# A fused DLRM tower on one core: new order of work at the chunk borders, the fetched rows split in three pieces, and a reordered start and tail

**Profiler page.** How to read it: one execution, slowest core, us unless ns; L and a number is a source line. 1 busy time by engine, 2 the same in 40 slices (tenths; PEclk the granted TensorE clock), 3 DMA queues, 4 the chain that set the end, 5 groups by cost and what they waited for, 6 DMA issues and landing times.

```text
span 234.6 us, 4541 instructions
## 1 busy us (share of the span) xinstructions
PE 214.4 (91%) x1601; PEld 167.7 (71%) x1601; DVE 161.9 (69%) x331; ACT 156.2 (67%) x302; POOL 117.9 (50%) x119
## 2 busy tenths in 40 slices
PE   4487998999889989997999999998999999999896
PEld 4477565677479756775676788885676888887895
DVE  3999899899645698998687773694968664543101
ACT  3996888789763577988668776597749575544101
POOL 4777777777777777778777777740000000000000
PEclk9979999999999999999999999999999999999999
DMA  4991079130000000000000000000000000000000
GB/s 130 248 288 17 11 211 287 47 99 7 6 10 7 10 7 7 9 7 4 7 10 7 7 10 6 7 4 3 0 1 3 1 0 3 0 3 0 0 3 0
DMA packets 8362, 8.72 MB, mean 37 GB/s; under 512 B 3095, under 2 KB 5948, under 8 KB 8340
## 3 DMA queue, kind: packets, MB, share of 16 engines
q1 hardware_dynamic: 4660, 7.48, 11.4%
q0 software_dynamic: 3680, 0.95, 4.3%
HBM read 8.42 MB, written 0.00 MB: 36 GB/s over the span
## 4 chain that ended last, share of the span: by engine, by line
PE 63%; ACT 13%; DVE 12%; issue 7%; DMA 4%; SPq 0%; ACTq 0%; DVEq 0%
PE turn_bank L519 15%; PE g_bank L497 7%; PE x_bank L463 7%; PE pair_bank L441 7%; PE x_bank L466 5%; PE x_bank L465 5%; ACT prod_hi L1001 5%; PE turn_bank L557 3%; DMA touch<-touches 3%; ACT prod L996 3%; PE turn_bank L530 2%; DVE prod_hi L837 2%; PE x_bank L475 2%; DVE prod_lo L837 2%; DVE onehot L765 1%
## 5 line engine op out<-in xcount | busy, mean ns | idle before, releaser
L416 POOL DMA_INDIRECT emb<-tbl,ids_sb x115 | 117.7, 1024 | 37.2 <-issue 34.7
L996 ACT ACTIVATE prod<-pair_bank 128x512 f32<-128x512 f32 (+1 forms) x112 | 66.0, 599 | 45.5 <-PE pair_bank L441 40.5
L463 PE MATMUL x_bank<-prod_hi,pair_w_hi 128*128 128x512 f32 (+1 forms) x112 | 63.0, 563 | 4.4 <-DVE later_looked L790 1.6
L837 DVE TENSOR_TENSOR prod_lo<-prod,prod_hi 128x512 fp32r<-128x512 f32 x96 | 65.0, 687 | 2.2
L441 PE MATMUL pair_bank<-x,sel 117*128 117x512 bf16 (+1 forms) x112 | 42.5, 384 | 0.2 <-ACT prod L996 0.2
L519 PE MATMUL turn_bank<-g_sb,w_sb 128*128 128x128 f32 x312 | 40.9, 279 | 1.3 <-DVE g_sb L857 0.7
L519 PEld LDWEIGHTS turn_bank<-g_sb,w_sb 128*128 128x128 f32 x312 | 38.5, 192 | 4.4 <-ACT g_sb L1023 1.7
L1001 ACT ACTIVATE prod_hi<-prod 128x512 fp32r<-128x512 f32 x64 | 40.1, 626 | 0.1
L466 PE MATMUL x_bank<-prod_hi,pair_w_lo 128*128 128x512 f32 x96 | 38.1, 396 | 0.0
L465 PE MATMUL x_bank<-prod_lo,pair_w_hi 128*128 128x512 f32 x96 | 37.9, 395 | 0.0
L827 DVE CAST prod_hi<-prod 128x512 fp32r<-128x512 f32 x48 | 20.7, 431 | 22.0 <-ACT prod L996 21.8
(11 more groups left out here) (137 smaller groups left out, 228.8 us busy)
## 6 DMA issues: line engine op xcount, KB each, us to landing
emb<-tbl,ids_sb POOLq DMA_INDIRECT x115, 2.3
tab<-small SPq DMA_DIRECT2D x2, 560.0 KB
wt<-w_top SPq DMA_DIRECT2D x2, 512.0 KB
tab<-small SPq DMA_DIRECT2D x1, 504.0 KB
wa<-pair_w_a SPq DMA_DIRECT2D x1, 448.0 KB, 5.7
wb<-pair_w_b SPq DMA_DIRECT2D x1, 448.0 KB, 6.2
wtd<-w_dense SPq DMA_DIRECT2D x1, 256.0 KB
dense_sb<-dense_t SPq DMA_DIRECT2D x1, 256.0 KB
```

Of the source, the lines that this page charges most:

```text
L416: pool.indirect_dma_start(out=emb[:, at:at + D], out_offset=None, in_=tables[f], in_offset=bass.IndirectOffsetOnAxis(ap=ids_sb[:, c * M + ...
L463: mm = pe.matmul(x1_banks[k % 2][:, :], pair_w_hi[p, t, :], hi(n), start=(t == 0), stop=(t == FULL))
L837: dve.tensor_tensor(lo(n), prod[rows, n % RING, :], prod_hi[rows, n % RING2, :], ALU.subtract).then_inc(lo_done, 1)
L996: act.activation(prod[0:ROWS[t], n % RING, :], pair_bank[n % 2][0:ROWS[t], :], ACT.Square).then_inc(sq_done, 1)
```

**Timings so far.**

| what | value |
|---|---|
| median of 3 runs | 237.59 us (237.53 to 238.8) |
| the profiled execution's own time | 236.46 us |
| its span | 234.6 us |
| PE / DVE / ACT / POOL busy | 214.4 / 161.9 / 156.2 / 117.9 us |
| mean granted TensorE clock | 0.993 |
| first border: PE busy in 66 to 69 us | 2.32 of 3.00 us |
| chunk 0's `layer2`: PE busy in 69 to 78.5 us | 9.50 of 9.50 us |
| chunk 1, PE busy in 87.5 to 106.4 us | 18.83 of 18.90 us |
| chunks 2 and 3, PE busy in 113 to 132 and 163 to 181 us | 17.95 of 19.00 and 17.29 of 18.00 us |
| tail: PE busy in 217 to 234.6 us | 14.93 of 17.60 us |

**Task.**

```python
def cross(x0, W0, W1):                      # x0: 512 x 39 x 16
    xk, outs = x0, []
    for W in (W0, W1):                      # each to 128 rows
        Wr = W.reshape(39, xk.shape[1], 128)
        xk = jnp.einsum('bid,bjd,ijh->bhd', x0, xk, Wr)
        outs.append(xk)
    return jnp.sum(jnp.concatenate(outs, axis=1), axis=-1)   # 512 x 256

e = jnp.stack([tbl_f[ids[:, f]] for f in range(39)], axis=1)
h = jnp.concatenate([cross(e, W0, W1), dense_ctx], axis=1)   # 512 x 272
h = jnp.maximum(h @ W_top1 + b_top1, 0.0)                    # 512
h = jnp.maximum(h @ W_top2 + b_top2, 0.0)                    # 256
y = h @ W_top3                                               # 1
```

**Change tried.** It has five parts.

- The rows of chunks 1 to 3 are split in pieces of 20, 12 and 7 fields, at tiles 1, 4 and 6 of the block before the border, instead of 32 and 7 fields at tiles 4 and 6.
- At the first border, TensorE begins the new chunk's pair sums ahead of `layer2`, does 13 of the 39 steps of `layer2` there and the other 26 in nine tiles of chunk 1, three to a tile. Four of chunk 2's one-hot rows move from chunk 1's first tiles to VectorE's queue just before this border.
- At the other borders the order of `layer1`, `round_hi` and `take_lo` around the transposes is another, and in the looked-up chunks the pick of looked-up rows comes ahead of the tile's rounding on both engines.
- The first MLP layer's bias moves into the dense product as one more row, and its eight small VectorE instructions become two wide ones, one tile earlier.
- Two of four dense products move ahead of chunk 0's transposes, into other banks; the tail's last contractions move ahead of the small products between them and the last `layer2`.

```diff
@@ -42,12 +42,12 @@
 LAG1 = 4
-LATE = (1, 2, 3)
-END = 32
+CUTS = (0, 20, 32, 39)
+
+SEAMS = (1,)
+SPLIT_AT = (1, 4, 6)
 TURNS = ((0, 5), (5, 11), (11, 16))
-
-SEAM = 1
 G_AT = (3, 6)
 MO = M + 1
...
@@ -169,7 +168,7 @@
         h2_banks = ([turn_bank] * M2, [turn_bank, g_bank[0]])
         y_bank = (turn_bank, g_bank[1])
-        dense_bank = [x1_banks[0], x1_banks[1], g_bank[0], g_bank[1]]
+        dense_bank = [g_bank[0], g_bank[1], x1_banks[1], turn_bank]
         id_bank = [turn_bank, x1_banks[0], g_bank[1], misc_bank]
         later_id_bank = [g_bank[0], x1_banks[1]]
...
@@ -265,22 +263,25 @@
         def pieces(c):
-            return c + len(PIECES) + sum(late <= c for late in LATE)
+            return len(PIECES) + c * len(SPLIT_AT)
         def wait_whole(eng, c, f1):
             if LOOKED[c]:
                 eng.wait_ge(words_done, lookups(c) if c or f1 == M else sum(f + w <= f1 for f, w, _ in SETS))
-            if c in LATE:
-                eng.wait_ge(gathered[c], 16 * (END - first_gathered(c)))
-                if f1 == M:
-                    eng.wait_ge(gathered_end[c], 16 * (M - END))
+            if c:
+                for p in range(len(SPLIT_AT)):
+                    if CUTS[p + 1] <= f1:
+                        eng.wait_ge(gathered[c][p], 16 * (CUTS[p + 1] - max(CUTS[p], first_gathered(c))))
             elif f1 == M:
-                eng.wait_ge(gathered[c], gathers(c))
+                eng.wait_ge(gathered[0][0], gathers(0))
         def piece(c, f1):
-            return [end for _, end in PIECES].index(f1) + 1 if c == 0 else pieces(c) - (f1 < M)
+            return pieces(c - 1) + CUTS.index(f1) if c else [end for _, end in PIECES].index(f1) + 1
+
+        def piece_of(c, f):
+            return [f < end for end in CUTS[1:]].index(True) if c else 0
         def rows_before(n):
@@ -335,6 +336,10 @@
                     turn_banks(c)[part][0:P3, 0:(d1 - d0) * CH // 2].bitcast(BF16).rearrange(
                         "p (d g b) -> p d g b", g=NB * NG * 2, b=QB))
+        def ended(k):
+
+            return (k + 1) % NB == 0 and (k + 1) // NB in SEAMS
+
         def block_rows(k):
             return x3[:, k // NB % 2, k % NB * NG * 2:(k % NB + 1) * NG * 2, :, :].rearrange("p g d b -> p (g d b)")
@@ -355,7 +360,7 @@
         def g_out(k, pair, half):
             if k == K - 1 and pair == 1:
-                return turned_x1(k)[:, 0:2 * QC] if half else turn_bank[:, 512 - 2 * QC:512]
+                return (turned_x1(k) if half else misc_bank)[:, 0:2 * QC]
             return g_bank[half][:, 0:2 * QC]
         def g_bank_cols(k, pair, half):
...
@@ -416,7 +420,7 @@
                     pool.indirect_dma_start(
                         out=emb[:, at:at + D], out_offset=None, in_=tables[f],
                         in_offset=bass.IndirectOffsetOnAxis(ap=ids_sb[:, c * M + f:c * M + f + 1], axis=0),
-                    ).then_inc(gathered_end[c] if c in LATE and f >= END else gathered[c], 16)
+                    ).then_inc(gathered[c][piece_of(c, f)], 16)
         @block.tensor
         def _(pe):
@@ -456,6 +460,8 @@
                 if t == 0:
                     wait(pe, x1_done, k - 1)
+                    if k == 1:
+                        pe.wait_ge(dense_act, 2)
                     c, j = divmod(k, NB)
                     if j in (1, 2) and c + 1 < NCH and LOOKED[c + 1]:
                         pe.wait_ge(picked, picks(c + 1, j - 1))
@@ -477,15 +483,14 @@
             def contract_d(k, pair):
-                if k == 0:
-                    pe.wait_ge(dense_act, 2)
+                if k == 0 and pair == 0:
+                    pe.wait_ge(dense_dve, 2)
                 if pair == 0:
                     pe.wait_ge(x1_done, k + 1)
                     pe.wait_ge(xblk_done, k + 1)
                 if k == K - 1 and pair == 1:
                     pe.wait_ge(x1_done, K + 1)
-                    pe.wait_ge(y_kept, NCH - 1)
                 else:
                     wait(pe, g_act, 2 * k + pair)
@@ -584,15 +589,14 @@
                 pe.wait_ge(sq_done, n - 1)
                 turn(c, 2)
                 contract_d(k - 1, 1)
-                layer2(c - 1, 0, 3)
                 select_pair(n)
                 select_pair(n + 1)
                 turn_x(k)
-                layer2(c - 1, 3, 15)
+                layer2(c - 1, 0, 4)
                 select_pair(n + 2)
-                layer2(c - 1, 15, 27)
+                layer2(c - 1, 4, 8)
                 select_pair(n + 3)
-                layer2(c - 1, 27, M)
+                layer2(c - 1, 8, 13)
             def step(n):
@@ -600,12 +604,12 @@
                 c, j, t = n // (NT * NB), n // NT % NB, n % NT
                 m = n - LAG1
                 k, u = divmod(m, NT)
-                if c == SEAM and j == 0 and t < LAG1:
+                if c in SEAMS and j == 0 and t < LAG1:
                     if t == 0:
                         seam(c)
                     return
-                late = c in LATE and j == 0
+                late = 1 <= c < NCH and j == 0
                 if late and t == 0:
                     layer1(m)
                     layer1(m + 1)
@@ -620,13 +624,13 @@
                     select_pair(n)
                 if m >= 0 and (not late or t >= LAG1):
                     layer1(m)
-                if late and t == 2:
-                    layer1(m + 1)
+                if late and t == 1:
+                    layer1(m + 2)
                 if t == 0 and n < TILES:
                     turn_x(n // NT)
-                if u == 0 and k >= 1 and k != NB * SEAM:
+                if u == 0 and k >= 1 and not ended(k - 1):
                     turn_x1(k - 1)
-                if u in G_AT and k >= 1 and k != NB * SEAM:
+                if u in G_AT and k >= 1 and not ended(k - 1):
                     contract_d(k - 1, G_AT.index(u))
                 if n >= TILES:
                     return
@@ -637,9 +641,11 @@
                         look_up_later(c + 1, j, 0, 2)
                     if j in (1, 2) and t < 2:
                         look_up_later(c + 1, j - 1, 2 * t + 2, min(2 * t + 4, HOT))
-                if j == 2 and c >= 1 and c != SEAM:
+                if c in SEAMS and 13 + 3 * (NT * j + t - LAG1) < M:
+                    layer2(c - 1, 13 + 3 * (NT * j + t - LAG1), min(16 + 3 * (NT * j + t - LAG1), M))
+                if j == 2 and c >= 1 and c not in SEAMS:
                     layer2(c - 1, 3 * t, 3 * t + 3)
-                if j == 3 and c >= 1 and t < 6 and c != SEAM:
+                if j == 3 and c >= 1 and t < 6 and c not in SEAMS:
                     layer2(c - 1, 21 + 3 * t, 24 + 3 * t)
                 if j == 0 and c >= 2 and t == 2:
                     mlp1(c - 2)
@@ -691,26 +697,25 @@
             mm.then_inc(touched, 1)
             pe.wait_ge(small_in, 32)
             pe.wait_ge(picked, len(SETS))
+
+            pe.wait_ge(dense_in, 32)
+            dense_part(0)
+            dense_part(1)
             for part in range(len(TURNS)):
                 turn(0, part)
-
-            pe.wait_ge(dense_in, 32)
-            pe.wait_ge(pair_w_done, 1)
-            dense_part(0)
-            dense_part(1)
             step(0)
             step(1)
+            pe.wait_ge(pair_w_done, 1)
             dense_part(2)
             step(2)
             dense_part(3)
             step(3)
-            pe.wait_ge(dense_dve, 2)
             pe.wait_ge(pair_w_split, 2)
             pe.wait_ge(idf_in, 16)
             for n in range(LAG1, NB * NT):
                 step(n)
             pe.wait_ge(w1_in, 16)
-            pe.wait_ge(mlp_in, 16 * 5)
+            pe.wait_ge(mlp_in, 16 * 4)
             for n in range(NB * NT, TILES):
                 step(n)
             step(TILES)
@@ -718,15 +723,16 @@
             mlp1(NCH - 2)
             step(TILES + 2)
             step(TILES + 3)
+            turn_x1(K - 1)
             mlp2(NCH - 2)
-            turn_x1(K - 1)
-            mlp3(NCH - 2)
-            pe.wait_ge(xblk_done, K)
-            pe.wait_ge(x1_done, K - 1)
-            for m in range(M1):
-                h1_part(NCH - 1, m, 0, True)
             for pair in range(2):
                 contract_d(K - 1, pair)
+            mlp3(NCH - 2)
+            for m in range(M1):
+                if m == M1 - 1:
+
+                    pe.wait_ge(g_act, 2 * K)
+                h1_part(NCH - 1, m, 0, True)
             layer2(NCH - 1, 0, M)
             last_mlp1()
             mlp2(NCH - 1, True)
@@ -840,7 +846,7 @@
             def tile(n):
                 if n < TILES + 1 and (n - 1) % NT in DVE_ROUNDS:
                     round_hi(n - 1)
-                if LAG <= n < TILES + LAG and not (n % (NT * NB) == 0 and n // (NT * NB) in LATE or n == NT * NB * SEAM + 1):
+                if LAG <= n < TILES + LAG and not (n % (NT * NB) == 0 and NT * NB <= n < TILES or n % (NT * NB) == 1 and NT * NB <= n < TILES):
                     take_lo(n - LAG)
             def spread_x(k):
@@ -857,69 +863,73 @@
```

(163 more changed lines are left out.)

**Effect.** Change in run time: -0.67%.

The changed kernel takes 236.82 us (median of 34 runs, 234.69 to 239.96) beside 237.83 us for the kernel before on the same chips (median of 34, 236.29 to 240.74). The ratio is 0.9933, 95% interval 0.9912 to 0.9953: faster by 0.7%, about 1.6 us. The ratio leaves out disturbed executions, the medians don't. The forecast was 235.2 us, range 233.7 to 236.9.

The account below looks back on a forecast made before the run. TensorE was taken to bound the kernel, busy 214.4 of 234.6 us. Gains of 1.3 (borders, capped by GpSimd), 0.4 (MLP) and 1.0 us (tail) sum to 2.7, of which 2.4 was taken: 235.2 us, range 233.7 to 236.9.

Parts of the forecast that it names:

- GpSimd caps it: At the third border: transposes can't begin before about 157.8 us, so the three borders together give at most 1.3 us.
- The borders are worth 2.1 us ahead of the cap: First border, chunk 1's first tiles and second border: TensorE waits that can go, counted as 0.7 us each.
- a wait before `layer2` at the first border: Behind the first border TensorE waits 0.68 us for a copy; pair sums ready to run then should save 0.7 us.
- the hole in chunk 1's first tiles: TensorE is idle for 0.9 us there; moving 26 steps of layer2 gives VectorE and ScalarE room, counted as 0.7 us.
- the second border: TensorE is idle for 1.4 us there, of which 0.7 us was counted as gain.
- The moved dense products: Chunk 0, before the first border: their gain is mostly lost there, as VectorE waits until 64.30 us for gathered rows.
- 0.4 us in the MLP and 1.0 us in the tail: Behind the last gather: shorter wait on chunk 3's MLP additions, 0.4 us; wide instructions and earlier contraction in the tail, 1.0 us.
- 0.3 us for the splits' added instructions: At every border: smaller pieces cost two more instructions on each of two engines, so 2.4 of 2.7 us was taken.

**Why the time fell by 0.7% and not by more.**

**The outcome.** The change is worth 1.6 us (ratio 0.9933) because its MLP and tail, which run where nothing else holds the kernel, give about 3 us, and what its new order at the borders gives is taken back by GpSimd's gathers, which run later than before: the third border's transposes begin 2.4 us later. The MLP and tail put alone into the kernel before brought its profiled span from 234.6 to 231.4 us, ratio 0.987 (0.9796 to 0.9943). The borders are limited by the gathers: with nine of the 115 gathers replaced by plain DMAs that don't follow the ids the changed kernel took 229.56 us, ratio 0.9633, while the same edit brought the kernel before only to 0.994.

**"GpSimd caps it": right, but the cap was put too early.** I forecast that the third border's transposes can't begin before 157.8 us: the last gather's end at 155.35 us, 1.5 us for the landing and 1.0 us for the splits. That capped the gain at the borders at 1.3 us. They began at 161.53 us, against 159.12 us before. The step that failed was to take GpSimd's pace from the kernel before. Its mean gather rose from 1024 to 1056 ns, and the last was issued at 158.14 us instead of 154.06 us. Landing and splits were as reckoned: the last gather took 0.94 us, and from its end at 159.08 us to the transposes it was 2.45 us. So instead of gaining 1.3 us up to there, the changed kernel lost 2.4 us.

**Where the gathers lost time.** Counted from 0 in order of issue, the gathers up to number 26 start within 0.15 us of each other in both kernels. Number 45, the first of chunk 2, starts at 62.94 us before and at 65.31 us after, and between it and the last one the changed kernel loses another 1.7 us. In the kernel before, the first border's transposes began only 0.2 us behind the earliest moment that the gathers allowed, so the 2.4 us show there as a wait of 2.10 us. The delay comes with the program: from gather 26 to gather 45 it is 25.6 to 25.7 us in the three traces with the old order and 26.8 to 28.0 us in the five with the new one. Its size is not fixed by VectorE's order alone. The kernel with the old MLP and tail gives VectorE the same instructions in the same order up to there, started gather 26 at 37.60 us instead of 37.38 us, and took 26.84 us where the changed kernel took 27.93 us. The traces show what stands beside a slow gather. First the kernel before, GpSimd and VectorE:

```profile
53.70 1.17 POOL L416 DMA_INDIRECT emb<-tbl,ids_sb  x1 [0.30 <-issue]
...
55.17 1.02 POOL L416 DMA_INDIRECT emb<-tbl,ids_sb  x1 [0.30 <-issue]
55.29 0.42 DVE L827 CAST prod_hi<-prod 128x512 fp32r<-128x512 f32 x1
55.62 0.68 DVE L837 TENSOR_TENSOR prod_lo<-prod,prod_hi 128x512 fp32r<-128x512 f32 x1
56.23 0.48 DVE L857 COPY g_sb<-g_bank 128x320 f32<-128x320 f32 x1
```

Then the kernel after in the same stretch:

```profile
53.45 1.39 POOL L420 DMA_INDIRECT emb<-tbl,ids_sb  x1 [0.30 <-issue]
...
55.15 1.99 POOL L420 DMA_INDIRECT emb<-tbl,ids_sb  x1 [0.31 <-issue]
55.31 0.68 DVE L843 TENSOR_TENSOR prod_lo<-prod,prod_hi 128x512 fp32r<-128x512 f32 x1
55.91 0.42 DVE L833 CAST prod_hi<-prod 128x512 fp32r<-128x512 f32 x1
56.24 0.68 DVE L843 TENSOR_TENSOR prod_lo<-prod,prod_hi 128x512 fp32r<-128x512 f32 x1
```

A gather that takes 0.94 us undisturbed takes 1.99 us here, while VectorE's instructions follow each other without a gap, and 1.99 us again at 105.51 us beside the same instructions. The kernel before has slow gathers too, one of 2.45 us at 107.53 us, but fewer in this stretch: from gather 26 to gather 45 four took over 1.2 us, and seven in the changed kernel. Just behind the first border, where VectorE is half idle, the changed kernel's gathers start every 1.25 us (seven from 65.31 to 74.05 us); between 37.38 and 57.45 us, with VectorE busy for 18.8 of 20.1 us, thirteen take 20.07 us, 1.54 us each, and 17.92 us before.

A gapless queue is not enough to slow a gather. I count the gathers that start behind 27 us in all eight traces. Of 73 with VectorE busy for less than a fifth of their time none took over 0.95 us; of 488 with VectorE busy for at least four fifths of it 240 took under 0.96 us, and the longest 2.45 us. Of the 131 that took over 1.2 us, 126 had `take_lo`'s instruction beside them, which reads two tensors from SBUF, the on-chip memory, but so had 223 of the 439 that took under 0.96 us. Where a gather falls among VectorE's instructions seems to decide, and that fits the 1.1 us by which the same order differed; it is an inference from these counts and no run tests it. The Trainium skill says why it may be so ("GPSIMD Engine Reference", Specifications): GpSimd's ways into SBUF are shared with VectorE, with contention when a VectorE instruction runs in a two-port mode or reads two inputs from SBUF. The traces agree as far as they go, by the 126 of 131.

Nor is it settled which part of the new order did it: with two pieces instead of three, and with the one-hot rows back in their old place, the way from gather 26 to gather 45 was 27.8 and 27.5 us, about as long as in the changed kernel. The earlier pick of looked-up rows and the new order at the start were not tried by themselves.

**"The borders are worth 2.1 us ahead of the cap": the mechanism was right, the size too small.** I had counted 0.7 us each for a wait before `layer2` at the first border, for the hole in chunk 1's first tiles and for the second border. The wait of 0.68 us before `layer2` went, and chunk 1's first tiles, with a hole of 0.9 us before, are full. With fewer gathers in both kernels, the way from the first border's transposes to the third's is 93.8 us in the old order and 89.9 us in the new: 3.9 us, of which about 0.9 us is the wide addition of the MLP. So some 3 us of border gain was there, and none of it reached the third border in the changed kernel. The moved dense products gave nothing at the first border: with fewer gathers its transposes begin at 65.60 us in the old order and at 65.75 us in the new, without a wait in either.

**What the waits cost.** TensorE waits for rows 2.10 us at the first border and 2.71 us at the third, beside 0.0 and 0.28 us before. Behind the first wait the granted clock stands at 0.50, the lower level of 1.2 GHz, from 68 to 71 us. The same instructions, from the first transpose to the first step of `layer2`, took 71.31 - 67.44 = 3.9 us there and 68.28 - 65.75 = 2.5 us in the kernel with fewer gathers, whose clock stood at 1.00. So the wait of 2.1 us cost 3.4 us in all. The way from the first border to the second shows the same 1.3 us: it is 44.1 us in the three traces of the new order with the lower clock behind that border, and 42.7 and 42.8 us in the two without.

**"0.4 us in the MLP and 1.0 us in the tail": the mechanism was right, the size too small by half.** Behind the third border's transposes the changed kernel needs 72.07 us instead of 75.48 us, 3.4 us less; the MLP and tail alone give 2.8 us of it. I had added up what stood on the chain, the additions and the copy. With the MLP and tail alone, chunk 3 gained 1.0 us up to the first MLP layer of chunk 2, which runs at the end of its tiles, where I forecast 0.4 us. The eight small instructions take 1.12 and 0.63 us of VectorE's queue there before, the two wide ones 0.68 and 0.43 us; that this held the tiles behind them is an inference. From there to the last `layer2` it gained 1.4 us, where the additions are off the chain, and from that to the end another 0.4 us; 1.0 us was forecast for both.

**The sum.** Against the forecast of 2.4 us of gain the traces give +2.4 us up to the third border and -3.4 us behind it, -1.0 us; the timed runs give -1.6 us. Two wrong terms of opposite sign, 1.3 us at the borders that came out as a loss of 2.4 us and 1.4 us behind them that came out as 3.4 us, kept the time inside the range. That is luck: the time was forecast better than it was understood. I also took off 0.3 us for the splits' added instructions; with two pieces the ratio was 0.9893 (0.9854 to 0.9931), which neither shows nor excludes that. The times alone don't fix the shares: the MLP and tail alone have a ratio of 0.987 (0.9796 to 0.9943), all but them 0.9965 (0.9929 to 1.0001).

**What to carry to other kernels.**

When a change makes the leading engine faster, look for the stream that it is about to catch up with, and give that stream's slack at every border a number; here it was about 1.3 us at the last border and 0.2 us at the first, and the change was worth more. Don't take that stream's pace from the old profile: an engine beside it that is kept busier may slow it, and then the cap moves the wrong way. Once a stream caps the kernel, shortening it comes first: nine gathers fewer were worth 3% to the new order and 0.6% to the old one.

**What the hardware did that was not expected.**

- A gather of 128 rows of 64 bytes takes 0.94 us on GpSimd with VectorE idle. Beside a VectorE that is busy for four fifths of that time and more it takes anything from 0.94 to 2.45 us, and the same instructions beside it gave the same 1.99 us twice in one execution.
- A wait of TensorE of 2.1 us and more before a border's transposes was followed by half the clock in five of six places, and once it was not. Windows of one microsecond:

| kernel, border | wait | granted clock behind it |
|---|---|---|
| after, 1st | 2.10 us | 0.50 or 0.51 in 68 to 71 us |
| after, 3rd | 2.71 us | 1.00 up to 170 us |
| one-hot rows back, 1st | 2.16 us | 0.50 in 71 to 73 us |
| one-hot rows back, 3rd | 2.80 us | 0.50 in 163 to 169 us |
| two pieces, 1st | 2.20 us | 0.50 in 70 to 72 us |
| two pieces, 3rd | 1.56 us | 1.00 up to 170 us |
| old MLP and tail, 1st | 0.90 us | 1.00 up to 74 us |
| old MLP and tail, 3rd | 2.87 us | 0.50 in 162 to 164 us |

The Trainium skill ("TensorE: Matmul & The Clock Gate", Part 1) has the array's clock fall to 1.2 GHz behind an idle stretch. The five places agree; the 2.71 us show that a wait of this length need not bring it.

- The spread of the times is not explained by these waits. The executions of the kernel with fewer gathers, which has no such wait, lie within 229.42 to 230.65 us (4 runs) and those of the changed kernel within 234.69 to 239.96 us (34 runs), but those of the kernel before, with no wait over 0.5 us before a border's transposes in its trace, lie within 236.29 to 240.74 us (34 runs).
